# A top-2 expert layer: its weights centred in pieces between the groups of the gating loop, its biases and first gates loaded in the gating stage

## The diff under test

The first layer's weights are centred in four pieces within the loop over groups, at groups 1, 3, 5 and 7, in place of all at once before it; the first piece waits until both weight matrices are loaded. The low part of the second layer's weights, one subtraction on GpSimd before, becomes four on VectorE, and its high part four copies on ScalarE in place of one. GpSimd clears only the diagonal entries of `beats` (every ninth). ScalarE takes the exponential of a chunk two groups later. A GELU of one column is put after the last exponential. The expert block's biases, and its first tile's gates (stored with the first chunk), are loaded in the gating block.

```diff
+TILES = [320] + [512] * 15 + [320]
...
+    W_AT = [2 + 2 * i for i in range(NW)]
...
+        warm = m.sb("m_warm", [S, 1])
...
             def _(sp):
                 sp.dma_start(wr[:], io["wr_t"]).then_inc(gate_in, 16)
                 sp.dma_start(br[:], row_broadcast(io["br"], S)).then_inc(gate_in, 16)
-                sp.dma_start(w1f[:], io["W1"].rearrange("e d h -> d e h")).then_inc(w1_in, 16)
-                sp.dma_start(w2f[:], io["W2"].rearrange("e (c p) d -> p (e c) d", p=D)).then_inc(w2_in, 16)
+                sp.dma_start(w1f[:], io["W1"].rearrange("e d h -> d e h")).then_inc(w_in, 16)
+                sp.dma_start(w2f[:], io["W2"].rearrange("e (c p) d -> p (e c) d", p=D)).then_inc(w_in, 16)
+                sp.dma_start(st["n_b1"][:], io["b1m_t"]).then_inc(st["biases_in"], 16)
+                sp.dma_start(st["n_b2"][:], io["b2m"]).then_inc(st["biases_in"], 16)
                 for k in range(len(CHUNKS)):
+                    if k == 1:
+                        sp.wait_ge(gates_out[0], 16)
+                        for n in range(E1 // 2):
+                            sp.dma_start(st["n_gate"][n][:, :, 0:st["n_first"]],
+                                         gates[2 * n:2 * n + 2].rearrange("e b s -> e (b s)")[:, 0:st["n_first"]].unsqueeze(0).broadcast_to([D, 2, st["n_first"]])
+                                         ).then_inc(st["gate_in"][n], 16)
+                        sp.dma_start(st["n_ct0"][:, 0:st["n_first"]], gates.rearrange("e b s -> e (b s)")[:, 0:st["n_first"]]).then_inc(st["gate_in"][1], 16)
                     sp.wait_ge(gt_ready, 2 * k + 2)
                     sp.dma_start(gates[:, images(k), :].rearrange("e b s -> b e s"),
                                  gt[k % 2][0:CHUNKS[k]].rearrange("b i e s -> b (i e) s")).then_inc(gates_out[k % 2], 16)
                 for p in range(2):
                     sp.wait_ge(gates_out[p], 16 * len(CHUNKS) // 2)
+                for n in range(E1 // 2):
+                    sp.wait_ge(st["gate_in"][n], 32 if n == 1 else 16)
 
             @block.gpsimd
             def _(pool):
-                nc.gpsimd.memset(beats[:], 0.0).then_inc(made_by_pool, 1)
+                nc.gpsimd.memset(beats[:].rearrange("s m a b -> s m (a b)")[:, :, ::E1 + 1], 0.0).then_inc(made_by_pool, 1)
...
                 pool.wait_ge(ln["steps"], LN_STEPS)
                 for p in range(1, B // PART):
                     wait(pool, x_turned, (p - PARTS + 1) * GP)
                     scaled_identity(nc.gpsimd.tensor_tensor, p).then_inc(made_by_pool, 1)
-                pool.wait_ge(w_kept, NW + 2)
-                nc.gpsimd.tensor_tensor(w2[1][:], w2f[:], w2[0][:], ALU.subtract)
 
...
+
+                def low_w2(i):
+                    dve.wait_ge(w2_high, i + 1)
+                    c = slice(i * 512, (i + 1) * 512)
+                    nc.vector.tensor_tensor(w2_flat[1][:, c], w2f_flat[:, c], w2_flat[0][:, c], ALU.subtract)
 
...
                 for i in range(NW):
...
                     low_w1(i)
+                    low_w2(i)
                 for k in range(len(CHUNKS)):
                     shift(k)
                     choose(k)
@@ -1487,25 +1506,33 @@
                         act.wait_ge(c_turned, 2 * k + i + 1)
                         nc.scalar.copy(gt[k % 2][0:CHUNKS[k], i], p_c[i][0:CHUNKS[k]]).then_inc(gt_ready, 1)
 
+                def high_w1(i):
+                    act.wait_ge(w_centred, i + 2)
+                    nc.scalar.copy(w1_flat[0][:, i * 512:(i + 1) * 512], p_w[i % 2][:]).then_inc(w_kept, 1)
+
+                def high_w2(i):
+                    if i == 0:
+                        act.wait_ge(w_in, 32)
+                    nc.scalar.copy(w2_flat[0][:, i * 512:(i + 1) * 512], w2f_flat[:, i * 512:(i + 1) * 512]).then_inc(w2_high, 1)
+
                 act.wait_ge(w_centred, 1)
                 nc.scalar.copy(wrc[:], bc(p_w[0][:, 0:E1], 1, WIDE // E1)).then_inc(w_kept, 1)
-                for i in range(NW):
-                    act.wait_ge(w_centred, i + 2)
-                    nc.scalar.copy(w1_flat[0][:, i * 512:(i + 1) * 512], p_w[i % 2][:]).then_inc(w_kept, 1)
                 for g in range(NG + 4):
                     if g < NG:
                         keep_x(g)
                     if 0 < g <= NG:
                         keep_logits(g - 1)
-                    if g == 4:
-                        act.wait_ge(w2_in, 16)
-                        nc.scalar.copy(w2[0][:], w2f[:]).then_inc(w_kept, 1)
+                    if g in W_AT:
+                        high_w1(W_AT.index(g))
+                    if g - 1 in W_AT:
+                        high_w2(W_AT.index(g - 1))
                     for k in range(len(CHUNKS) - 1):
-                        if g == ENDS[k] // G + 1:
+                        if g == ENDS[k] // G + 3:
                             exponent(k)
                         if g == min(ENDS[k] // G + 13, NG + 3):
                             keep_gates(k)
                 exponent(len(CHUNKS) - 1)
+                nc.scalar.activation(warm[:], st["minus_half"][:, 0:1], ACT.Gelu)
                 keep_gates(len(CHUNKS) - 1)
 
             @block.tensor
@@ -1539,17 +1566,21 @@
                             last = nc.tensor.transpose(p_c[i][0:CHUNKS[k], j, :], ex[:, images(k), i * E1 // 2 + j], ident[0:S, 0:S])
                         last.then_inc(c_turned, 1)
 
+                def centre_w1(i):
+                    if i == 0:
+                        pe.wait_ge(w_in, 32)
+                    wait(pe, w1_low, i - 1)
+                    nc.tensor.matmul(p_w[i % 2][:], cmat[:], w1f_flat[:, i * 512:(i + 1) * 512], start=True, stop=True).then_inc(w_centred, 1)
+
                 pe.wait_ge(cmat_made, 1)
                 pe.wait_ge(gate_in, 32)
                 nc.tensor.matmul(p_w[0][:, 0:E1], cmat[:], wr[:], start=True, stop=True).then_inc(w_centred, 1)
...
-                pe.wait_ge(w1_in, 16)
                 pe.wait_ge(w_kept, 1)
-                for i in range(NW):
-                    wait(pe, w1_low, i - 1)
-                    nc.tensor.matmul(p_w[i % 2][:], cmat[:], w1f_flat[:, i * 512:(i + 1) * 512], start=True, stop=True).then_inc(w_centred, 1)
                 for g in range(NG + 4):
                     if g < NG:
                         turn_x(g)
+                    if g + 1 in W_AT:
+                        centre_w1(W_AT.index(g + 1))
                     if 0 < g <= NG:
                         gates(g - 1)
                     for k in range(len(CHUNKS) - 1):
...
-    DOWN, HS, HB, PB = 5, 4, 6, 4
-    WT = 512
-    SIZES = [320] + [WT] * 15 + [320]
...
+    DOWN, HS, HB, PB, WT = 5, 4, 6, E1 // 2, max(TILES)
+    SIZES = TILES
...
-        b1, b2 = m.sb("n_b1", [D, NI]), m.sb("n_b2", [E1, D])
-        gate = [m.sb(f"n_gate{i}", [D, 2, WT]) for i in range(PB)]
-        ct = [m.sb(f"n_ct{i}", [E1, WT]) for i in range(2)]
+        b1, b2 = st["n_b1"], st["n_b2"]
+        gate, ct = st["n_gate"], [st["n_ct0"], m.sb("n_ct1", [E1, WT])]
...
-        biases_in, gate_in = m.sem("n_biases_in"), [m.sem(f"n_gate_in{i}") for i in range(PB)]
+        biases_in, gate_in = st["biases_in"], st["gate_in"]
...
-                sp.dma_start(b1[:], io["b1m_t"]).then_inc(biases_in, 16)
-                sp.dma_start(b2[:], io["b2m"]).then_inc(biases_in, 16)
...
                 for t in range(NT):
                     for k in range(PB):
+                        if t == 0:
+                            continue
                         load(t, k)
...
+                  n_b1=m.sb("n_b1", [D, NI]), n_b2=m.sb("n_b2", [E1, D]), n_first=TILES[0],
+                  n_ct0=st["stats"][0:E1].rearrange("s b c -> s (b c)")[:, 0:max(TILES)],
+                  n_gate=[m.sb(f"n_gate{i}", [D, 2, max(TILES)]) for i in range(E1 // 2)],
+                  biases_in=m.sem("n_biases_in"), gate_in=[m.sem(f"n_gate_in{i}") for i in range(E1 // 2)],
```

More of the change, by code:

```diff
@@ L1375, in top2_gates @@
         p_c = [m.ps(f"m_pc{i}", [MOST, E1 // 2, S]) for i in range(2)]
+        warm = m.sb("m_warm", [S, 1])
         ln = ln_statistics(nc, st, m, "m")
-        gate_in, w1_in, w2_in = m.sem("m_gate_in"), m.sem("m_w1_in"), m.sem("m_w2_in")
+        gate_in, w_in = m.sem("m_gate_in"), m.sem("m_w_in")
         cmat_made, made_by_pool = m.sem("m_cmat_made"), m.sem("m_made_by_pool")
-        w_centred, w_kept, w1_low = m.sem("m_w_centred"), m.sem("m_w_kept"), m.sem("m_w1_low")
+        w_centred, w_kept, w1_low, w2_high = m.sem("m_w_centred"), m.sem("m_w_kept"), m.sem("m_w1_low"), m.sem("m_w2_high")
         diag_by_dve = m.sem("m_diag_by_dve")
@@ L1389, in top2_gates @@
         c_turned, gt_ready, gates_out = m.sem("m_c_turned"), m.sem("m_gt_ready"), [m.sem(f"m_gates_out{i}") for i in range(2)]
+        w2_flat, w2f_flat = [t[:].rearrange("p i d -> p (i d)") for t in w2], w2f[:].rearrange("p i d -> p (i d)")
         w1_flat, w1f_flat = [t[:].rearrange("p e h -> p (e h)") for t in w1], w1f[:].rearrange("p e h -> p (e h)")
```

## What the kernel has to compute

```python
def _L1_ffn_ref(x, Wr, br, W1, b1, W2, b2):     # 8 experts, 256 hidden units
    xf = x.reshape(n, d)
    logits = xf @ Wr.T + br
    probs = jax.nn.softmax(logits, axis=-1)
    top2_prob, top2_idx = jax.lax.top_k(probs, 2)
    comb = jnp.zeros((n, e), x.dtype).at[jnp.arange(n)[:, None], top2_idx].add(top2_prob)
    h = jax.nn.gelu(jnp.einsum('nd,edh->enh', xf, W1) + b1[:, None, :], approximate=False)
    o = jnp.einsum('enh,ehd->end', h, W2) + b2[:, None, :]
    y = jnp.einsum('ne,end->nd', comb, o)
    return y.reshape(b, s, d)
...
    h = h + _L1_ffn_ref(_layernorm(h, axis=-1), L1_ffn_Wr, L1_ffn_br, L1_ffn_W1, L1_ffn_b1, L1_ffn_W2, L1_ffn_b2)
```

## Baseline

| What | Value |
|---|---|
| Time, median of 3 runs | 1659.65 us (1649.2, 1659.65, 1660.19) |
| Profiled execution: time, span | 1650.7 us, 1648.9 us |
| Busy share of the span | PE 90%, PEld 71%, DVE 76%, ACT 58%, POOL 41% |
| Gating block, first issue to the next block's first | 1156.04 to 1239.56 us |
| Granted clock of TensorE in it, share of full | 0.66 at 1150 to 1170 us, 1.00 at 1170 to 1200, 0.73 at 1200 to 1210, 0.50 at 1210 to 1240 |
| Last two chunks on VectorE | 1219.48 to 1229.40 us, and 1229.44 to 1235.83 us |
| Expert block | 1239.56 us to the end |
| Chain of waits, from 1125 to 1262 us | begins at the expert block's first issue (1239.51 us) |

### Its profile

One profiled execution on the slowest core, in us unless ns is written; L12 is line 12 of the kernel. 1 busy time (PEld: TensorE's weight loads), 2 busy tenths in 40 slices (PEclk: granted clock), 3 DMA queues, 4 the chain that ended last, 5 costly groups with the idle time before them and its releaser, 6 DMA issues. The chain is left out here.

```text
span 1648.9 us, 28296 instructions
## 1 busy us (share of the span) xinstructions
PE 1480.6 (90%) x9794; PEld 1175.9 (71%) x9794; DVE 1256.7 (76%) x2422; ACT 954.3 (58%) x1872; POOL 678.6 (41%) x774
## 2 busy tenths in 40 slices
PE   6999996887798996899989889987778999999998
PEld 5777775776688476666667667665677777777777
DVE  6888877887676367588788888885566887888876
ACT  5767653554232442566666566652327787787876
POOL 0000000111576001255566556555315766676665
PEclk9999998999565997799899999996868999999999
DMA  9888950000343000000000000000105444444442
GB/s 358 329 335 334 344 203 8 2 1 2 89 105 95 26 1 19 1 2 2 1 2 1 2 2 1 2 1 1 52 7 116 95 104 98 90 103 97 96 101 47
DMA packets 69387, 134.98 MB, mean 82 GB/s; under 512 B 27213, under 2 KB 40054, under 8 KB 62974
## 3 DMA queue, kind: packets, MB, share of 16 engines
q1 hardware_dynamic: 69246, 133.17, 27.4%
HBM read 124.33 MB, written 8.82 MB: 81 GB/s over the span
## 5 line engine op out<-in xcount | busy, mean ns | idle before, releaser
L1643 POOL TENSOR_TENSOR n_hsp<-n_hs,n_hsp 128x512 fp32r<-128x512 f32 (+1 forms) x204 | 276.7, 1359 | 162.0 <-ACT n_hsp L1706 156.1
L1662 DVE TENSOR_TENSOR n_hs<-n_ph,n_gate 128x512 f32<-128x512 f32 (+1 forms) x272 | 175.7, 660 | 84.0 <-ACT n_ph L1700 77.4
L1726 PE MATMUL n_ph<-n_xs,n_w 128*128 128x512 f32 (+1 forms) x816 | 231.1, 392 | 5.6 <-DMA n_b<-in_b2m 4.4
L1726 PE MATMUL n_py<-n_hsp,n_w 128*128 128x512 f32 (+1 forms) x816 | 226.0, 386 | 1.3 <-DVE n_hsp L1668 0.6
L1700 ACT ACTIVATE n_ph<-n_ph,n_b 128x512 f32<-128x512 f32 (+1 forms) x272 | 174.6, 642 | 52.6 <-PE n_ph L1726 51.8
L145 DVE TENSOR_TENSOR tok_xl<-tok_x,tok_xh 128x2560 fp32r<-128x2560 f32 (+2 forms) x80 | 171.7, 2179 | 23.7 <-ACT tok_xh L139 23.3
L1726 PEld LDWEIGHTS n_ph<-n_xs,n_w 128*128 128x128 f32 x816 | 148.5, 190 | 46.9 <-DVE n_hs L1662 13.4
L412 POOL TENSOR_TENSOR a_pr<-a_ex,a_inv 65x260 f32<-65x260 f32 x32 | 19.7, 615 | 386.9 <-DVE a_inv L395 386.9
L1706 ACT CAST n_hsp<-n_hs 128x512 fp32r<-128x512 f32 (+1 forms) x272 | 162.1, 596 | 25.1 <-DVE n_hs L1662 23.3
L1726 PEld LDWEIGHTS n_py<-n_hsp,n_w 128*128 128x128 f32 x816 | 150.3, 188 | 34.1 <-ACT n_hsp L1706 1.4
L139 ACT CAST tok_xh<-tok_x 128x2560 fp32r<-128x2560 f32 x64 | 134.6, 2127 | 45.7 <-PE p_emb L195 43.5
(11 more groups left out here) (244 smaller groups left out, 3230.4 us busy)
## 6 DMA issues: line engine op xcount, KB each, us to landing
tok_x<-in_patches SPq DMA_DIRECT2D x48, 1280.0 KB, 5.7
n_gate<-gates_by_expert SPq DMA_DIRECT2D x60, 512.0 KB, 4.9
tok_x<-in_patches SPq DMA_DIRECT2D x16, 768.0 KB, 5.2
weighted_rows<-r_woh SPq DMA_DIRECT2D x16, 260.0 KB, 3.8
selt<-weighted_rows SPq DMA_DIRECT2D x16, 260.0 KB, 3.1
out<-n_ho SPq DMA_DIRECT2D x32, 130.0 KB
n_gate<-gates_by_expert SPq DMA_DIRECT2D x8, 320.0 KB, 4.9
r_idxb<-chosen_rows SPq DMA_DIRECT2D x16, 130.0 KB
```

The source lines that it names most:

```text
L1643: nc.gpsimd.tensor_tensor(hsp[n % HB][1][:, c], hs[n % HS][:, c], hsp[n % HB][0][:, c], ALU.subtract).then_inc(low_by_pool, 1)
L1662: nc.vector.tensor_tensor(hs[n % HS][:, c], p_h[n % 4][:, c], gate[e // 2][:, e % 2, c], ALU.mult).then_inc(scaled, 1)
L1726: ins = nc.tensor.matmul(out, w[i], x[j], start=first and i + j == 0, stop=last and i == 1)
```

## Timing with the edit

New time over old: 1.0141, so slower.

The change made the kernel slower: 1681.54 us median (1679.85 to 1685.07, 4 runs) against 1659.92 us before (1649.2 to 1660.69, 4 runs), a ratio of 1.0141 with a 95% interval of 1.0103 to 1.0179. Ratios leave out executions more than 1.5% above the kernel's fastest; since the state of TensorE's clock is itself the subject here, all times are listed where they differ.

The account below looks back on a forecast made before the run. TensorE's group loop and VectorE's chunks were taken to bound the gating block, TensorE the expert block. Savings of 8.5 + 2.5 + 3 = 14 us gave 1637 or 1646 us; forecast 1643 us, between 1632 and 1653 us.

Parts of the forecast that it names:

- The loop at full clock without the collision: Gating block: GpSimd's subtraction no longer slows VectorE's bias addition, the clock holds, and the block ends about 8.5 us earlier.
- The front: Gating block before the loop: 6.31 us of centring goes but returns inside the loop, partly at slow clock; 2.5 us saved.
- The expert block's start: First tile of the expert block: the gates' transfer of 5.09 us is gone, some 3 us less.
- The rest of the expert block unchanged: Expert block behind its start: bound by TensorE, with no saving or loss counted in the sum.
- The other side: Gating loop: late weight matrices and pieces starve TensorE, clock mostly 0.50, about 25 us more, near 1670 us; over 1% slower: 0.02.

## Review

### Why the prediction was wrong

**The main cause of the slowdown: the change took away the matmuls that lifted TensorE's clock.** Before, four centring matmuls of 128 rows and 512 columns ran in a row ahead of the loop over groups; the clock went from 0.50 to 1.00 while they ran, and the loop kept it for 24 groups. After the change these matmuls come one at a time between the groups. The loop starts at 0.50 and, in both traced executions of the changed kernel, stays there to its end, although TensorE is busy all the time: groups are 2.59 us apart in place of 1.36 us, and the gating block takes 114.1 us in place of 83.5 us. With only the centring put back ahead of the loop, the block took 74.5 us and the kernel 1637.5 us. With the pieces left in the loop and four unused matmuls of full height put in front, the clock rose within them, the block took 72.9 us, and three of four executions took 1638.6 to 1644.5 us. The move alone does not cost this much each time: with the centring in pieces as the only change, ten executions took 1653.6 to 1680.0 us, a median of 1666.1 against 1660.2 us before; the one traced, among the slowest, stayed at 0.50 through the loop and had a block of 110.3 us.

The Trainium skill, "TensorE: Matmul & The Clock Gate", Part 1, says that the throttled clock is the default and that activity releases it. The traces agree so far: 0.50 after the idle gap at the block's start, 1.00 after the full-height run. They also show 85 us in which TensorE was recorded as busy and the clock stayed at 0.50.

Point by point:

- *The loop at full clock without the collision, 8.5 us less.* The mechanism was right: GpSimd's 4.61 us subtraction no longer holds up VectorE, whose bias addition fell from 4.78 to 0.49 us. With the clock up, in the kernel with the centring ahead, the block is 9.1 us shorter than before (74.5 against 83.5 us). What failed was the premise, "I expect the clock to hold": it had to be raised first. (The working counts nine groups at the slow clock; behind the 24 at 1.00 the trace has eight. The 8.5 us follow from VectorE's chunks and do not change.)
- *The front, 2.5 us less.* This is the step that failed. The prediction counted the 6.31 us of centring as time to be moved, "partly at the slow clock", and did not ask what had raised the clock. Against the same kernel with the centring ahead, the move cost 39.6 us in the block (114.1 against 74.5 us), and the whole change 30.6 us. The saving showed only where something else lifted the clock (72.9 us with the unused matmuls and the pieces).
- *The expert block's start, 3 us less.* Right: the first tile was closed 21.0 us after the block's start in place of 24.0 us.
- *The rest of the expert block unchanged* (the sum has no term for it). Wrong, by 7.0 us to the good: fifteen tiles took some 0.47 us less each. It goes with where the tiles lie in on-chip memory: the kernel before with only those places changed had the same pace, 24.00 us for a tile, in one execution on another chip. With the start it hid a third of the loss in the gating block.
- *The other side, near 1670 us with the clock at 0.50 for most of the loop.* The slow clock was foreseen, but for the wrong reason, since both weight matrices had landed when the first piece was due and TensorE did not run dry; and all times slower by over 1% had a chance of 0.02 together.

Sum as measured: +30.6 us in the gating block, -3.0 and -7.0 us in the expert block, +20.6 us; the medians differ by 21.6 us.

What stays open: when the clock rises within the loop. It did so in one traced execution, of the changed kernel with unused matmuls on 65 rows in front, at about 1193.6 us, soon after the last piece. The kernel before with the pieces alone varied from 1653.6 to 1680.0 us over ten executions, the changed kernel only from 1673.2 to 1685.1 us over eight; why the rise should be rarer in the latter was not found. One of the four executions with full-height matmuls in front took 1682.7 us. The matmuls on 65 rows also multiplied other values than those on 128, so which of the two made the difference is not shown.

### What to carry to other kernels

Before spreading or removing wide matmuls at the head of a stage, look in the profile at where TensorE's clock rises and what ran there: work that looks like a delay may be what carries the clock for the loop behind it. Here four unused matmuls in an idle gap took a block from 114.1 to 72.9 us. A loop's pace at 1.00 says that it kept the clock, not that it would have reached it. When two kernels differ in the pace of instructions that are the same, compare the places of their tiles too.

### What the runs showed that was not expected

- A loop whose matmuls were recorded busy for 85 us on end stayed at 0.50, while the same loop stayed at 1.00 once it was there. While four unused 512-column matmuls on 128 rows ran, the clock rose from 0.50 to 1.00; while four on 65 rows ran, with other values and for 6.30 us, it fell to 0.50 and stayed there. Each was traced once.
- With only the places of tiles changed, the mean of a 512-column matmul in the expert block went from 396 to 390 ns (second product) and from 400 to 396 ns (first), and the block from 409.3 to 402.6 us (one execution, on another chip). The Trainium skill, "SBUF — State Buffer", section "SBUF: two separate sides", says that on the engines' side only the port pair that VectorE and GpSimd share causes contention; by what way the places act on TensorE no run here shows.
